# Later steps for the rest of the second half's first block, the last quarter's high parts in halves, and a bank cleared in step 7

**Profiler page.** The page is one execution under the profiler, slowest core; times in us unless marked ns, Lnnn a source line. Parts: engine busy times, 40 slices in busy tenths (PEclk is TensorE's granted clock), DMA queues, the critical chain, the costliest instruction groups (busy, mean ns, idle before and its releaser), DMA issues.

```text
span 399.8 us, 6426 instructions; the slowest of 8 cores (396.7 to 399.8 us)
## 1 busy us (share of the span) xinstructions
PE 363.4 (91%) x2518; PEld 259.7 (65%) x2518; DVE 215.6 (54%) x438; ACT 205.1 (51%) x362; POOL 125.6 (31%) x152
## 2 busy tenths in 40 slices
PE   7786976999999989989999999989988997899995
PEld 7445544667788877755556557889843443489994
DVE  3368296657886676266343225474479881153321
ACT  2272754274555556525445555546602778754552
POOL 4233561000100054735213215565601000046563
PEclk9999999899999999999999999999989999999999
DMA  7995000003200002800000000003600000000000
GB/s 149 291 297 165 0 2 0 0 0 48 25 0 2 0 0 61 167 11 2 3 1 2 3 0 0 2 2 118 121 0 3 3 5 3 2 2 13 2 2 13
DMA packets 14057, 15.16 MB, mean 38 GB/s; under 512 B 1510, under 2 KB 11158, under 8 KB 13782
## 3 DMA queue, kind: packets, MB, share of 16 engines
q1 hardware_dynamic: 13596, 14.29, 14.3%
q10 hardware_dynamic: 432, 0.47, 0.6%
HBM read 12.08 MB, written 2.67 MB: 37 GB/s over the span
## 4 chain that ended last, share of the span: by engine, by line
PE 58%; DVE 10%; ACT 8%; issue 4%; POOL 3%; DMA 3%; SPq 1%; POOLq 0%; DVEq 0%
PE ps L786 9%; PE ps L787 8%; PE ps L788 8%; PE ps L823 5%; PE ps L825 4%; PE ps L824 4%; PE ps L984 4%; PE ps L900 3%; DVE negp L1484 3%; PE ps L952 3%; PE ps L912 2%; PE ps L960 2%; ACT h_hi L1166 2%; DMA q_all<-qd 2%; PE ps L675 2%
## 5 line engine op out<-in xcount | busy, mean ns | idle before, releaser
L662 POOL TENSOR_TENSOR h_lo<-hid,h_hi 128x512 fp32r<-128x512 f32 x64 | 82.2, 1287 | 152.8 <-ACT h_hi L1166 152.7
L1160 ACT ACTIVATE sg<-ps 128x512 f32<-128x512 f32 x88 | 52.5, 598 | 88.3 <-PE ps L788 87.9
L786 PE MATMUL ps<-xn_hi,w_hi 128*128 128x512 f32 (+1 forms) x256 | 92.0, 359 | 1.9 <-DVE hid L1427 0.9
L1427 DVE TENSOR_TENSOR hid<-sg,ps 128x512 f32<-128x512 f32 x88 | 60.1, 683 | 52.4 <-PE ps L788 51.3
L787 PE MATMUL ps<-xn_lo,w_hi 128*128 128x512 f32 (+1 forms) x256 | 86.9, 339 | 0.0
L788 PE MATMUL ps<-xn_hi,w_lo 128*128 128x512 f32 (+1 forms) x256 | 86.6, 338 | 0.0
L1166 ACT CAST h_hi<-hid 128x512 fp32r<-128x512 f32 x96 | 58.9, 613 | 9.8 <-DVE hid L1427 9.1
L1240 ACT ACTIVATE pr<-ps 128x512 f32<-128x512 f32 x80 | 44.7, 597 | 29.7 <-PE ps L960 22.1
L786 PEld LDWEIGHTS ps<-xn_hi,w_hi 128*128 128x128 f32 x256 | 48.5, 190 | 12.4 <-issue 3.0
L788 PEld LDWEIGHTS ps<-xn_hi,w_lo 128*128 128x128 f32 x256 | 48.6, 190 | 5.5
L787 PEld LDWEIGHTS ps<-xn_lo,w_hi 128*128 128x128 f32 x256 | 48.7, 190 | 5.0 <-issue 0.7
(11 more groups left out here) (164 smaller groups left out, 426.9 us busy)
## 6 DMA issues: line engine op xcount, KB each, us to landing
w_raw<-in_Wg SPq DMA_DIRECT2D x4, 512.0 KB, 10.6
w_raw<-in_Wu SPq DMA_DIRECT2D x4, 512.0 KB, 8.4
w_raw<-in_Wd SPq DMA_DIRECT2D x4, 512.0 KB, 10.7
k_all<-kd SPq DMA_DIRECT2D x4, 256.0 KB, 4.5
kd<-k_part SPq DMA_DIRECT2D x2, 384.0 KB, 3.1
q_all<-qd SPq DMA_DIRECT2D x4, 192.0 KB, 6.4
x<-in_hidden SPq DMA_DIRECT2D x2, 256.0 KB, 5.2
rinv<-in_rinv SPq DMA_DIRECT2D x1, 512.0 KB, 11.4
```

Source lines behind the costliest of these rows:

```text
L662: g.tensor_tensor(h_lo[:, k % H_BUFS, :], hid[:, k % 4, :], h_hi[:, k % H_BUFS, :].bitcast(F32), ALU.subtract).then_inc(f["hlo"], 1)
L786: pe.matmul(dst[:, at], w_hi[m][:, w], x_hi[:, tok], start=True, stop=False)
L1160: a.activation(sg[:, k % 2, :], gate_bank(k), ACT.Silu).then_inc(f["gated"], 1)
L1427: v.tensor_tensor(hid[:, k % 4, :], sg[:, k % 2, :], up_bank(k), ALU.mult).then_inc(f["prod"], 1)
```

**Old kernel.**

| what | value |
|---|---|
| times of three runs | 402.97, 415.31, 415.85 us |
| profiled execution: its own time, span of its slowest core | 401.63 us, 399.8 us |
| spans of the eight cores | 396.7 to 399.8 us |
| TensorE busy | 363.4 us (91%) |
| VectorE busy | 215.6 us (54%) |
| ScalarE busy | 205.1 us (51%) |
| GpSimd busy | 125.6 us (31%) |
| first product of step 0 on TensorE | 54.58 us |
| TensorE's share of the chain that ended last | 58% |

**Reference program.**

```python
x = x + conv_attn_boom(layernorm(x))     # "first block": conv, cumulative means of q and k, gelu MLP
x = x + ffn(layernorm(x))                # 8 experts, gate/up 128x512 each, down 512x128
x = x + attention(layernorm(x))          # 16 heads, causal, with alibi
x = x + ffn(layernorm(x))
# first block, inside:
pooled_q = cumsum(q) / scale             # cumq, meanq
pooled_k = cumsum(pooled_q * k) / scale  # kq, cumk, meank
x = x + pooled_k * v                     # vq, a2
h = gelu(ln(x) @ Wb + bb) @ Wu + bu      # T9 (transpose), stats9, norm9, T10, h3, up, hid1, gelu, down
return x + h                             # y, T13, x1
# ffn:
acc = acc + (silu(x @ wg) * (x @ wu)) @ wd
```

**Change tried.** In `LEFT` the operations `meank`, `vq` and `a2` of the second tile, which stood ahead of the steps or in step 0, get entries (steps 0, 1, 1); T9 moves from step 1 to 2, and what follows it moves two steps later. The high parts of the last weight quarter are no longer cast ahead of step 0 in three casts of 1024 columns but in six of 512, one in each of the steps 9 to 14, and the low parts get other steps. The second tile's statistics, normalisation and transpose for the network (`fstats`, `fnorm`, `fT`) move two steps later. Clearing the bank of the attention's output moves from step 0 to 7. GpSimd's low part of the second quarter's third weight waits for `a2` in place of `meank`.

```diff
--- before.py
+++ after.py
@@ -92,11 +92,13 @@
 OWN_EVEN, OWN_ODD, OWN_EVEN_Q, OWN_ODD_Q = range(4)
 
 
-LEFT = {"T9": 1, "stats9": 1, "norm9": 2, "T10": 3, "h3": 3, "up": (4, 4, 5, 5), "hid1": (4, 4, 5, 5), "gelu": 6,
-        "down": (8, 8, 9, 9), "y": 9, "T13": 10, "x1": 10}
-
-
-LOW_AT = (4, 5, 6, 7, 8, 9, 14, 17, 18, 19, 20, 21)
+LEFT = {"meank": 0, "vq": 1, "a2": 1, "T9": 2, "stats9": 3, "norm9": 4, "T10": 5, "h3": 5, "up": (6, 6, 7, 7),
+        "hid1": (6, 6, 7, 7), "gelu": 8, "down": (10, 10, 11, 11), "y": 11, "T13": 12, "x1": 12}
+
+
+LOW_AT = (5, 7, 8, 9, 10, 12, 16, 18, 19, 20, 21, 22)
+
+HIGH_AT = (9, 10, 11, 12, 13, 14)
 
 
 FFN_BANKS = 3
@@ -169,9 +171,12 @@
             put(PER * k, 0, "left", (name, c))
     for c, k in enumerate(LOW_AT):
         put(PER * k + 1, 0, "w_low", (2 + c // 6, c % 6 // 2, c % 2))
-    put(PER * 12, 0, "fstats", 1)
-    put(PER * 13 + 1, 0, "fnorm", 1)
-    put(PER * 15, 0, "fT", 1)
+    for c, k in enumerate(HIGH_AT):
+        put(PER * k + 2, 0, "w_high", (3, c // 2, c % 2))
+    put(PER * 7, 0, "o_zeros", 0)
+    put(PER * 14, 0, "fstats", 1)
+    put(PER * 15 + 1, 0, "fnorm", 1)
+    put(PER * 17, 0, "fT", 1)
 
 
 
@@ -640,7 +645,7 @@
             pool.wait_ge(f["norm"], SUB)
             pool.wait_ge(s["a_meanq"], 2)
             low_part(1, 1)
-            pool.wait_ge(s["a_meank"], 2)
+            pool.wait_ge(s["a_a2"], 2)
             low_part(1, 2)
             inner_norm(6, "a_mv9", 1, True)
             def entry(name, i):
@@ -1128,6 +1133,10 @@
                 for m in parts:
                     a.copy(w_hi[m][:, quarter], w_raw[m][:, quarter]).then_inc(s[f"split_hi{r}"], 1)
 
+            def high_half(r, m, part):
+                h = slice(r * QW + part * QW // 2, r * QW + (part + 1) * QW // 2)
+                a.copy(w_hi[m][:, h], w_raw[m][:, h]).then_inc(s[f"split_hi{r}"], 1)
+
             for c in range(2):
                 step("tok", 0, c)
             act.wait_ge(s["par_loaded"], 16)
@@ -1220,6 +1229,8 @@
             def entry(name, i):
                 if name == "left":
                     step(i[0], 1, i[1])
+                if name == "w_high":
+                    high_half(*i)
                 if name == "fT":
                     x_high(i)
                 if name == "silu":
@@ -1252,7 +1263,6 @@
                     a.copy(ctxT[:], bank(T_BANK)[:, 0:NQ]).then_inc(T["c_out"], 1)
 
             x_high(0)
-            high_part(3)
             for run, (k0, k1) in enumerate(RUNS):
                 for e in BETWEEN[run]:
                     entry(*e)
@@ -1410,7 +1420,6 @@
             x_low(0)
             step("kq", 1)
             step("cumk", 1)
-            step("meank", 1)
 
             def product(k):
 
@@ -1492,9 +1501,11 @@
             def entry(name, i):
                 if name == "left":
                     step(i[0], 1, i[1])
+                if name == "o_zeros":
+                    v.memset(bank(O_BANK), 0.0).then_inc(T["o_zeros"], 1)
                 if name == "w_low":
                     r, m, part = i
-                    dve.wait_ge(s[f"split_hi{r}"], m + 1)
+                    dve.wait_ge(s[f"split_hi{r}"], m + 1 if r < 3 else 2 * m + part + 1)
                     half = slice(r * QW + part * QW // 2, r * QW + (part + 1) * QW // 2)
                     v.tensor_tensor(w_lo[m][:, half], w_raw[m][:, half], w_hi[m][:, half].bitcast(F32), ALU.subtract
                                     ).then_inc(s[f"split_lo{r}"], 1)
@@ -1537,10 +1548,6 @@
                 for e in BETWEEN[run]:
                     entry(*e)
                 product(k0)
-                if run == 0:
-                    step("vq", 1)
-                    step("a2", 1)
-                    v.memset(bank(O_BANK), 0.0).then_inc(T["o_zeros"], 1)
                 for k in range(k0, k1):
                     if k < FIRST_POOL_LOW:
                         low(k)
```

**Effect.** Change in run time: +1.0%.

The change made the kernel slower: the ratio to the kernel before is 1.0102, with a 95% interval of 1.0059 to 1.0146, about 4.1 us of 403.15 us (402.97 and 403.33 us before, 407.25 and 407.31 us after). In other executions of either kernel, and on cores 6 and 7 of the profiled one (414.83 us, span 413.0 us), TensorE was granted 0.81 of its clock from about 44 to 206 us, so the ratio leaves such executions out and what follows reads the six cores that had their full clock.

A forecast was written before the change was run, and what follows sets the result against it. It took TensorE to set the pace, held by VectorE's and ScalarE's work on the second 512 tokens' first block; 1 to 2 us back, less 0.6 at T9, about 1 us under 402.97, gave 402.0 us, between 398.5 and 415.5.

The forecast's parts named there:

- The change moves T9 ... a wait of about 2.0 instead of 1.4 us: Second tile's first block: `vq` and `a2` go behind step 1's low part, so TensorE waits 2.0 instead of 1.4 us at T9.
- T10 follows the statistics by two steps as before: At T10, the inner normalisation: statistics end at 64.9 us, casts at 68.7, 3.8 us later, about 2.3 us of it unhidden again.
- The first activation 1.1 us earlier: Start of the gated network's steps: the 2.95 us cast ahead of the first activation goes, which starts 1.1 us earlier.
- 1.0 of the 1.71 us of `a2`: Second tile's `a2`: 1.0 of its 1.71 us goes, as GpSimd's low part no longer overlaps it.
- That gives back 1 to 2 us, less 0.6 at T9: First steps: the earlier first activation and shorter `a2` give back 1 to 2 us, less 0.6 for the longer wait at T9.
- the prediction's own rule: First steps: TensorE's work stays the same, so only its waits and clock can give time back, some 5 us at most.
- So that wait and the low clock stay: At T10: the wait for the inner normalisation, about 2.3 us, and the low clock behind it, 0.65 before, stay.
- The sentence on the other side: First steps: a clock drop from T9's longer wait, 1.4 us, and halves too close behind gelu would make some 405.5 us.
- Its other half: ScalarE: the cast's halves follow its long gelu too closely, costing 0.5 us for each of two steps.
- The cast's halves fit in ScalarE's idle time: Steps 9 to 14: the halves of the last quarter's cast fit in ScalarE's idle time; no cost was given.
- Sum: about 1 us less: Whole kernel: gains and the T9 loss together give about 1 us less than 402.97 us, the lowest time before.

**Why the prediction was wrong.**

The prediction was a change too small to see, 402.0 us, about 1 us less than before. The kernel became 1.0% slower, 4.1 us. That 407.3 us lies inside the stated range is no merit of the reasoning: the range was as wide as the times before lay apart.

**The main cause**, which the prediction did not see: the change puts the last of the last weight quarter's six low parts from step 21 into step 22, where VectorE does it behind the product of step 23, and the gate product of step 24, the first to use that quarter, waits for all six. TensorE, the engine that does the matrix products, stands 1.8 us, and VectorE's products of steps 23 and 24 start 4.1 us apart or more in place of 2.08. That is 2.0 us of the loss on each core at full clock. With all else of the change kept and the low parts done by step 21, the cores that had their full clock took a median span of 398.2 us, as before the change (398.2), where the change took 402.6; so all of the loss hangs on the place of these low parts (the other five come earlier in that version, too). With this one number put into the kernel before, alone, such cores took 400.3 us, and the kernel 0.42% more (0.13 to 0.70%). In these runs TensorE was granted 0.81 of its clock from 44 to 206 us on most cores; by the time of the whole kernel, which they set, the version with the low parts by step 21 came to 0.9989, 1.0009 and 0.9981 of the time before, and the change itself to 1.0009 and 1.0028 beside the last two.

**The second part**, behind the waits, is TensorE's clock, of which 1.2 of 2.4 GHz were granted for some microseconds behind its longer waits: those for `a2` (ahead of T9, the transpose of its result) and for the inner normalisation (ahead of T10, the next transpose), and the new one. In the first tile's steps each core of the kernel before fell to half once, behind T10, or not at all; of the six cores that had their full clock otherwise, each fell once more or for longer with the change: behind the new wait (1.6 us on cores 0, 2 and 4), longer behind T10 (1.3 us on cores 1 and 5), or behind T9 too and longer behind T10 (2.7 us on core 3). From VectorE's product of step 0 to that of step 15 that makes 48.6, 50.0 or 51.3 us for the same work, and 47.3 where the waits were filled with spare products and the clock did not fall. Together with the 2.0 us, and less 0.2 us by which a core with one fall now comes sooner from its first gate product to step 15, it is 3.4 us on core 0, 3.1 on core 1 and 4.5 on core 3 (measured: 3.3, 3.3 and 4.5); the kernel ends with its slowest core. How often the clock falls behind T9 and T10 differs from core to core, and the 398.2 us with these two where the change put them show no lasting loss by it. On core 3 TensorE was busy for 1.61 us of the four ahead of the fall at T10, and products that fill the two waits kept the clock from falling to half there on all eight cores. The Trainium skill (TensorE: Matmul & The Clock Gate, section "What's actually happening") calls the half clock the default, which activity lifts; the traces agree with it.

Point by point:

- "The change moves T9 ... a wait of about 2.0 instead of 1.4 us": right in kind, it was 1.8.
- "T10 follows the statistics by two steps as before": right, 2.3 us again.
- The first activation 1.1 us earlier without the 2.95 us cast ahead of it: 0.9 (1.9 us after the first gate product before, 1.0 now), of which 0.7 reached the product of step 0.
- "1.0 of the 1.71 us of `a2`" saved: `a2` takes 0.69 us, but the low part of step 2 takes 1.75 in place of 0.69, as GpSimd's low part, made to wait for `a2`, now overlaps that one.
- "That gives back 1 to 2 us, less 0.6 at T9": these are times of ScalarE and VectorE, and by the prediction's own rule only TensorE's waits and clock give time back. TensorE had waited 0.2 us for the first activation; that wait went, and the one at T9 grew by 0.4.
- "So that wait and the low clock stay": both did, and on three of the six cores the half clock behind T10 lasted twice as long. The sentence on the other side priced one more fall of the clock at 1.4 us, which is the size it has, but laid it to the wait at T9 alone; it came there on one core of six, and on three behind the wait that no one had looked for. Its other half, a loss behind the gelu by the cast's halves, did not come.
- "The cast's halves fit in ScalarE's idle time": right; no new wait of TensorE is ended by ScalarE, and with both causes out (below) the stage takes as long as before.
- "Sum: about 1 us less": **the step that failed.** The sum has no term for the low parts, though the diff moves all twelve. Each has a place that it is put in and a step that needs it; for the last of them the one had moved and the other had not. In place of 1 us less there was a new wait of TensorE of 1.8 us, which put 2.0 us more between two products of VectorE, and the half clock behind it on three cores.

What is left when both causes are out is nothing: with the low parts done by step 21 and the waits filled, two cores at full clock took 82.7 us from the first gate product to VectorE's product of step 31, and the kernel before 82.6 us on its two cores without the half clock. There the moved operations themselves cost nothing and bring nothing.

What stays open: at a clock of 0.81 the change cost only 0.1 to 0.3%. There the new wait was 1.5 us and no core of 16 fell to the half clock behind it; that this is why is not shown. The late low part alone brought half of the loss (2.1 of 4.4 us, on eight cores). And in one of two comparisons at 0.81 the earlier low parts gained nothing (1.0009 both); its trace shows a longer half clock near 301 us, in the second half of the attention, but not that this is the reason.

**What to carry to other kernels.**

When a diff moves a list of background operations, write two columns for each entry, the place that issues it and the first instruction that needs it, counted in the order of the engine that needs it: here the gate product of step 24 is issued before the down products of step 23. A wait of TensorE has to be priced with the clock behind it; a few products into a spare bank, shorter than the wait, keep the clock, and too many cost what they overrun. When the operation that waits on a shared access is moved, look for what it will meet at its new place.

**What the runs showed of the hardware.**

- The cores of one execution differ in how long TensorE has the half clock: from the product of step 0 to that of step 15 they took 48.6, 50.0 or 51.3 us for the same work, 47.3 without it. A time that is the maximum of eight cores inherits that.
- TensorE was granted 0.81 of its clock on most cores from about 44 us on in the later runs, and the full clock again at about 206 us, while it was as busy as before (windows, the change run last, core 0):

```profile
160.00:200.00 40.00, 40.00 (x173) 28.73 (x172) 20.11 (x34) 17.51 (x34) 18.69 (x23) 0.81 0.26 60
220.00:260.00 40.00, 38.67 (x323) 24.42 (x323) 13.26 (x27) 21.09 (x40) 10.56 (x12) 1.00 0.01 2
```

  The Trainium skill (TensorE: Matmul & The Clock Gate, section "Seeing it yourself") tells of a limiter that takes a die to 13/16 of the clock, 0.81, when three of its cores run dense products, for as long as the load lasts. The figure agrees.
- The identity product of 128 columns is two entries on TensorE and takes about 0.28 us at a clock of 0.81 (3.38 us for 12).
